# Reordering the head and the end of the last stage of a two-layer transformer kernel: shared gate and up first, projections on banks of their own, last norms in pairs

## The chip, the cores and the metric

The kernel runs on one core of one Trainium2 chip. The metric is the device time of one execution in microseconds; the number compared is the median of several executions. Five engines work side by side, each in its own program order, and wait for each other with semaphores: TensorE (PE, with its weight loads as PEld), VectorE (DVE), ScalarE (ACT), GpSimd (POOL) and SyncE (SP). SP issues most DMAs; POOL issues the indirect (gather and scatter) ones.

## The reference, cut to what matters

Two transformer layers on x of 2 x 1024 rows of 256 numbers, each an attention and a feed-forward part, with a layer norm behind every residual. The change touches only what follows the attention of layer 1:

```python
x = _layernorm(x + _L1_attn_ref(...))          # out = attention rows @ Wo.T + bo
x = _layernorm(x + _L1_ffn_ref(...))           # the result

def _L1_ffn_ref(x, gate_w, wg, wu, wd, sg, su, sd):
    scores = softmax(xf @ gate_w.T)            # 8 experts
    topk_w, topk_i = top_k(scores, 2)          # two experts for each row, weights normalised
    y = sum over the two experts of weight * ((silu(xf @ wg) * (xf @ wu)) @ wd)
    shared = silu(xf @ sg) * (xf @ su) @ sd
    return y + shared
```

## The kernel before, in words

The 2048 rows are held as four chunks of 512 rows (`NC` = 4, chunk `c` or `m`), each of four tiles of 128 rows (`CT` = 4). All data is 32-bit float in this stage. PSUM is `ps`, eight banks of 512 numbers per partition. Chunks 0 and 1 (batch row 0, called b = 0) are taken through projection, norm, gating logits and expert choice while the attention of layer 1 still runs (class `Route`); chunks 2 and 3 (b = 1) follow in `tail`.

Each engine's program of `tail` is a list of calls written out by hand; nothing reorders it. Its steps, by the names and lines that the profile shows:

- `project(m)` (L2206, 16 PE instructions): attention rows times Wo for chunk m. `summed(m)` on DVE (L2347) adds the residual; then come four row statistics (L320), their aggregation (L333), twelve small operations for one over the root of the variance (L336, L289 to L295, L338) and four applies (L345). The chunk's normalised rows then stand in `xres`, and `s_norm` rises.
- `turn(m)` (L2234, PE transposes), `keep_turned(m)` (ACT copy L2164), `logits(m)` (L463, 16 short PE instructions), `keep_logits(m)` (DVE L541).
- `gate_up(v)` (L2223, 8 PE instructions): half v % 2 of the shared gate and up products of chunk v // 2. `silu(v)` (ACT L2159), `multiplied(v)` (DVE L2360), `down(c)` (L2253), `accumulate(c)` (DVE L2369) complete the shared part.
- `send(b)` (POOL L2130, 16 indirect DMAs for each b) puts each row to its two experts' places in `sent`; SP loads the sorted rows back in five pieces (`load`, L2097: 1, 3, 5, 7 and 7 blocks of 128 rows). 23 blocks for each b, 46 in all, go through the block loop: `turn_block` (L2280), `gate_up_block` (L2294), `turn_hidden` (L2302), `down_block` (L2310) on PE, with ACT (L2174, L2189, L2181) and DVE (L2375, L2380) between them, and a store by SP (`made`, L2103).
- `fetch(b)` (POOL L2139, 16 indirect DMAs) brings the experts' rows back, `weigh(c)` (DVE L2389, 8 operations) adds them with their weights, the last norm of chunk c is made by `statistics` and `scaled` (which also applies), and SP stores it (`out`, L2120).

At the head of the tail PE waits (`bank_free`) until DVE has copied the last attention output from its bank (`take`, L1266) and then runs `project(2)`, `gate_up(0)`, `gate_up(1)`, `project(3)`, `turn(2)`, `logits(2)`, `down(0)`, `turn(3)`, `logits(3)`. Both projections use banks 6 and 7, where the attention output and the ranks stood. Ahead of that copy DVE runs `seat(0)` (L622 to L635, where `s_place` lets POOL begin its sends) and `weights(0)` (L587 to L589). At the end DVE norms each chunk by itself, statistics to apply, and ACT does nothing between its last silus.

## Time and profile before

| | us |
|---|---|
| median of 3 runs (709.55 to 715.89) | 713.04 |
| the profiled execution | 710.76 |
| its span, first to last instruction | 709.0 |
| busy in the span: PE / DVE / ACT / POOL | 636.8 / 391.4 / 407.7 / 234.7 |
| mean granted TensorE clock | 0.949 |
| the tail: from the end of attention (544.8) to the span's end | 164.2 |

PE is called busy for 90% of the span, but matmuls are pipelined, so this is no measure of how near it is to its limit. The tail has three stages with different limits: its head (544.8 to 577), the block loop (577 to 660) and its end (660 to 709). The views read are the chain of waits, which follows the work that ended last, the timeline, and windows that give each stage's granted clock (1.00 is 2.4 GHz, 0.50 is 1.2 GHz).

### The profile page before, as it was taken

What the parts mean: (1) busy time and instruction counts of PE and PEld (TensorE: products, weight loads), DVE (VectorE), ACT (ScalarE), POOL (GpSimd) and SP (SyncE); (2) the same over time, 40 slices, a digit from 0 to 9 for tenths busy, and PEclk for the clock granted to TensorE, in tenths of its full rate; (3) what the DMA queues carried; (4) which work ended last, traced back from release to release, by engine and by line L of the source; (5) the groups of instructions that cost most, each with busy time, mean ns of one, the idle gap of its engine ahead of it and who ended that gap; (6) DMA issues with size and microseconds to landing.
All of it is one profiled execution on the core that took longest, in us unless ns stands there. A gap on an engine that the chain in (4) does not pass through costs nothing.

```text
span 709.0 us, 11064 instructions
## 1 busy us (share of the span) xinstructions
PE 636.8 (90%) x3717; PEld 300.1 (42%) x3717; DVE 391.4 (55%) x999; ACT 407.7 (57%) x611; POOL 234.7 (33%) x255
## 2 busy tenths in 40 slices
PE   4998798999998979898988999999997989999981
PEld 1554522222332325444432222233432677878541
DVE  1478713533387597979751322337557754326577
ACT  0235685888777762525646888877776134555210
POOL 0002532433433321231462443342223705235440
PEclk9999597999999999999998999999999989999997
DMA  8600143222133678991235445445461254575331
GB/s 273 176 0 10 42 73 63 46 49 51 34 55 56 64 69 70 69 67 23 33 60 88 75 81 82 74 68 87 74 199 52 98 186 142 180 231 162 121 95 60
DMA packets 52073, 62.68 MB, mean 88 GB/s; under 512 B 10118, under 2 KB 38787, under 8 KB 51859
## 3 DMA queue, kind: packets, MB, share of 16 engines
q1 hardware_dynamic: 48939, 53.50, 40.2%
q0 software_dynamic: 3072, 8.39, 3.8%
q8 instruction: 34, 0.56, 0.3%
q14 instruction: 28, 0.23, 0.1%
HBM read 28.79 MB, written 18.35 MB: 66 GB/s over the span
## 4 chain that ended last, share of the span: by engine, by line
PE 59%; DVE 18%; SPq 8%; ACT 6%; issue 5%; DMA 3%; DVEq 0%; POOL 0%; ACTq 0%; POOLq 0%
PE ps L1361 16%; PE ps L1344 14%; PE ps L2294 5%; ACT probs L1428 3%; PE ps L2223 3%; PE ps L2310 2%; SPq L1056 2%; SPq L1081 2%; PE ps L1737 2%; PE ps L1724 2%; DVE stats L320 2%; DVE raw L1266 2%; PE ps L708 2%; PE ps L732 1%; PE ps L2253 1%
## 5 line engine op out<-in xcount | busy, mean ns | idle before, releaser
L1428 ACT ACTIVATE probs<-ps 128x1024 f32<-128x1024 f32 (+1 forms) x320 | 276.2, 962 | 67.5 <-PE ps L1344 67.2
L1344 PE MATMUL ps<-ops_mem 99*128 99x512 bf16 (+3 forms) x768 | 165.7, 338 | 13.0 <-issue 6.5
L1361 PE MATMUL ps<-probs,vstat 128*32 128x512 f32 (+3 forms) x1536 | 167.1, 507 | 6.5 <-DVE raw L1266 6.0
L1439 POOL TENSOR_SCALAR_AFFINE_SELECT probs<-probs 128x512 f32<-128x512 f32 x128 | 84.7, 662 | 210.4 <-ACT probs L1428 209.9
L1344 PEld LDWEIGHTS ps<-ops_mem 99*128 99x128 bf16 x768 | 58.4, 99 | 160.0 <-ACT probs L1428 86.5
L1266 DVE COPY raw<-ps 128x512 f32<-128x512 f32 x32 | 22.1, 691 | 143.2 <-PE ps L1361 143.2
L1361 PEld LDWEIGHTS ps<-probs,vstat 128*32 128x32 f32 x1536 | 31.2, 109 | 69.9 <-issue 47.8
L2294 PE MATMUL ps<-parts_mem 128*128 x184 | 49.0, 390 | 2.2 <-ACT parts_mem L2174 2.2
L2139 POOL DMA_INDIRECT yT<-made,w1qkv x32 | 31.0, 969 | 42.7 <-DMA made<-parts_mem 33.6
L2130 POOL DMA_INDIRECT sent<-xres,w1qkv x32 | 31.9, 997 | 33.1 <-DVE w1qkv L630 20.5
L883 POOL TENSOR_TENSOR parts_mem<-parts_mem 128x512 bf16<-128x512 f32 x12 | 13.8, 1157 | 70.5 <-DVE probs L952 57.5
L2380 DVE COPY parts_mem<-ps 128x128 f32<-128x128 f32 x46 | 13.4, 292 | 40.8 <-PE ps L2302 40.3
L2294 PEld LDWEIGHTS ps<-parts_mem 128*128 128x128 f32 x184 | 32.4, 196 | 5.4 <-issue 2.7
L1899 POOL TENSOR_TENSOR parts_mem<-probs,parts_mem 128x512 bf16<-128x512 f32 x16 | 18.5, 1166 | 46.9 <-ACT parts_mem L1865 46.9
L708 PE MATMUL ps<-yT,probs 128*128 128x512 f32 x48 | 26.6, 681 | 7.0 <-DMA yT<-in_xT 7.0
L812 ACT COPY ops_mem<-ps 128x512 f32<-128x512 f32 x12 | 7.0, 586 | 44.8 <-PE ps L732 44.8
L1737 PE MATMUL ps<-ops_mem,w1qkv 128*128 128x512 f32 x64 | 30.9, 605 | 0.0
L2310 PE MATMUL ps<-parts_mem 128*128 x92 | 27.9, 387 | 0.0
L2159 ACT ACTIVATE ops_mem<-ps 128x512 f32<-128x512 f32 x8 | 4.8, 598 | 39.8 <-PE ps L2223 39.8
L2181 ACT COPY parts_mem<-ps 128x256 f32<-128x256 f32 x46 | 17.1, 373 | 17.2 <-PE ps L2310 14.6
L1278 DVE TENSOR_TENSOR yT<-raw,den 128x512 f32<-128x512 f32 x32 | 26.3, 822 | 1.1
L1273 DVE STREAM_TRANSPOSE den<-raw 128x512 f32<-128x512 f32 x32 | 22.6, 708 | 4.5 <-DMA yT<-in_zeros 3.9
(216 smaller groups left out, 914.5 us busy)
## 6 DMA issues: line engine op xcount, KB each, us to landing
ops_mem<-parts_mem SPq DMA_DIRECT2D x276, 64.0 KB
sent<-in_zero_row SPq DMA_DIRECT2D x2, 2944.0 KB, 68.3
made<-parts_mem SPq DMA_DIRECT2D x46, 128.0 KB, 2.0
probs<-sent SPq DMA_DIRECT2D x4, 896.0 KB, 7.9
ops_mem<-parts_mem SPq DMA_DIRECT2D x66, 32.0 KB
yT<-in_xT SPq DMA_DIRECT2D x4, 512.0 KB, 7.9
xres<-in_x SPq DMA_DIRECT2D x1, 2048.0 KB, 14.4
parts_mem<-in_wgu SPq DMA_DIRECT2D x2, 1024.0 KB, 7.5
```

The costliest lines, as they stand in the source:

```text
L708: last = nc.tensor.matmul(ps[:, A + AT[m, n] % 2, :], w0qkv[:, kk, n * P:(n + 1) * P], xT0[:, kk, m * CH:(m + 1) * CH], start=kk == 0, sto ...
L1266: nc.vector.tensor_copy(raw[:, :], ps[:, AV, :]).then_inc(s_taken, 1)
L1278: nc.vector.tensor_tensor(yT[:, i, c * CH:(c + 1) * CH], raw[:, :], den[:, :], ALU.mult).then_inc(s_y, 1)
L1344: last = nc.tensor.matmul(ps[:, bank, o:o + CH - lo], kT[0:KDIM, buf, h if kh == GH else 0, kt * P:(kt + 1) * P], qT[0:KDIM, buf, h, c * C ...
L1361: last = nc.tensor.matmul(ps[32 * h:32 * h + 32, AV, lo:CH], vstat[:, i % 2, kt, h if kh == GH else 0, :], probs[:, s % PRING, h, 0:CH - l ...
L1428: nc.scalar.activation(o, banks, ACT.Exp, scale=score_scale).then_inc(s_exp, 1)
L1439: nc.gpsimd.affine_select(out=block_, in_=block_, compare_op=ALU.is_ge, fill=0.0, base=0, pattern=[[0, GH], [1, P]], channel_multiplier=-1 ...
L1737: last = nc.tensor.matmul(ps[:, A + n % 2, :], w1qkv[:, kk, n * P:(n + 1) * P], xT1[:, kk, :], start=kk == 0, stop=kk == 1)
L2130: nc.gpsimd.indirect_dma_start(out=sent[b], out_offset=bass.IndirectOffsetOnAxis(ap=place[:, b, k * TPB + t:k * TPB + t + 1], axis=0), in_ ...
L2139: nc.gpsimd.indirect_dma_start(out=back[:, b * TPB + t, k, :], out_offset=None, in_=made[b], in_offset=bass.IndirectOffsetOnAxis(ap=place[ ...
L2294: last = nc.tensor.matmul(ps[:, 2 + n % 2, 0:C], xTb[:, n % 2, kk, :], wgu[:, kk, bass.ds(at[n], C)], start=kk == 0, stop=kk == 1)
L2310: nc.tensor.matmul(ps[:, 6 + n % 2, 0:C], hTB[:, n % 2, :], wd[:, bass.ds(at[n], C)], start=True, stop=True).then_inc(s_pe_tail, 1)
```

## The change

It touches `tail` and one line of `Route`. PE begins the tail with `gate_up(0)`, ahead of the wait for the attention's bank; then both projections run, on banks of their own (6 and 7 for chunk 2, 4 and 5 for chunk 3), then `gate_up(1)`. DVE takes `weights(0)` from ahead of the copy of the last attention output to behind the second norm, and runs both sums and the products of the shared part between the norms in a new order. At the end the statistics of two chunks (0 and 1, then 2 and 3) are kept in two slots, and the aggregation and the twelve small operations are made once for both. Chunks 0, 1 and 2 are applied by ACT (`applied`, the existing `apply_norm`), chunk 3 by DVE; `s_ready` counts the pairs and the last apply.

```diff
                     self.seat(dve, 0)
-                    self.weights(dve, 0)
...
+            SUMS_AT = {2: 6, 3: 4}
...
                 for c in range(NC):
-                    sp.wait_ge(s_o, c + 1)
+                    sp.wait_ge(*((s_o, c + 1) if c < NC - 1 else (s_ready, 3)))
                     sp.dma_start(o[:, c * CT:(c + 1) * CT, :], x_of(c)).then_inc(s_stored, 16)
...
-                for v in range(2, 2 * NC):
+                def applied(c):
+                    act.wait_ge(s_ready, c // 2 + 1)
+                    apply_norm(x_of(c), accs[c], c % 2).then_inc(s_o, 1)
+
+                for v in range(2, 7):
                     silu(v)
+                applied(0)
+                applied(1)
+                silu(7)
+                applied(2)
...
-                    if m == 3:
-                        pe.wait_ge(s_dve_tail, dve_at["summed", 2])
                     for t in range(CT):
                         for g in range(NG // 2):
-                            last = nc.tensor.matmul(ps[:, 6 + t // 2, (t % 2) * C:(t % 2) * C + C],
+                            last = nc.tensor.matmul(ps[:, SUMS_AT[m] + t // 2, (t % 2) * C:(t % 2) * C + C],
...
+                pe.wait_ge(s_exp_w, 16 * len(expert_weights))
+                gate_up(0)
                 bank_free(pe)
                 route.seven(pe, route.RANKS + 1)
                 project(2)
-                pe.wait_ge(s_exp_w, 16 * len(expert_weights))
-                gate_up(0)
+                project(3)
                 gate_up(1)
-                project(3)
                 turn(2)
                 logits(2)
                 down(0)
...
+                def statistics(c):
+                    for t in range(CT):
+                        last = vec.bn_stats(stats[:, c % 2, t, :], accs[c][:, t, :])
+                    end.then(last)
+
+                def scaled(c):
+
+                    of = Norm(dve, 0, s_dve_end, accs[c], 0, 2)
+                    of.k.base = end.n
+                    of.k.then(of.statistics(1, accs[c]))
+                    of.scale()
+                    end.n += NORM_COUNT
+                    dve.sem_inc(s_ready, 1)
...
+                multiplied(0)
                 summed(2)
-                multiplied(0)
+                normed(2)
+                summed(3)
                 multiplied(1)
-                summed(3)
+                normed(3)
+                route.weights(dve, 0)
                 keep_logits(2)
                 accumulate(0)
                 keep_logits(3)
...
-                of = normalised(0, range(CT))
-                statistics(of)
-                scaled(of, 0)
+                statistics(0)
                 multiplied(2)
                 multiplied(3)
                 multiplied(4)
                 accumulate(1)
+                scaled(1)
                 multiplied(5)
-                of = normalised(1, range(CT))
-                statistics(of)
-                scaled(of, 1)
                 multiplied(6)
                 weigh(2)
                 accumulate(2)
+                statistics(2)
                 multiplied(7)
-                of = normalised(2, range(CT))
-                statistics(of)
-                scaled(of, 2)
                 weigh(3)
                 accumulate(3)
-                of = normalised(3, range(CT))
-                statistics(of)
-                scaled(of, 3)
+                scaled(3)
+                for t in range(CT):
+                    last = vec.tensor_scalar(x_of(3)[:, t, :], accs[3][:, t, :], mean_vars[:, 1, t, 0:1],
+                                             norm_small[:, 1, 1, t:t + 1], ALU.subtract, ALU.mult)
+                last.then_inc(s_ready, 1)
```

The first place is PE at the end of attention. Before (L609 are the ranks, L1361 the last attention product; `s_taken1` is DVE's copy of the attention output, `s_exp_w` the expert weights, `s_moe_xT` the transposed rows of a chunk):

```order
L609 MATMUL ps<-w1qkv,parts_mem 128x8 x8
L1361 MATMUL ps<-probs,vstat 32x128 [waits s_mask1,s_exp1]
L1361 MATMUL ps<-probs,vstat 32x128 x3
L2206 MATMUL ps<-wo,ops_mem 128x256 [waits s_yst1,s_evicted,s_taken1]
L2206 MATMUL ps<-wo,ops_mem 128x256 x7
L2223 MATMUL ps<-rope,parts_mem 128x512 [waits s_moe_xT,s_exp_w]
L2223 MATMUL ps<-rope,parts_mem 128x512 x3
L2223 MATMUL ps<-rope,parts_mem 128x512 [waits s_moe_xT]
L2223 MATMUL ps<-rope,parts_mem 128x512 x3
L2206 MATMUL ps<-wo,ops_mem 128x256 [waits s_dve_tail,s_last_yst]
L2206 MATMUL ps<-wo,ops_mem 128x256 x7
```

The same place of the changed kernel (L2230 is `gate_up`, L2213 `project`, L2240 `turn`):

```order
L608 MATMUL ps<-w1qkv,parts_mem 128x8 x8
L1360 MATMUL ps<-probs,vstat 32x128 [waits s_mask1,s_exp1]
L1360 MATMUL ps<-probs,vstat 32x128 x3
L2230 MATMUL ps<-rope,parts_mem 128x512 [waits s_moe_xT,s_exp_w]
L2230 MATMUL ps<-rope,parts_mem 128x512 x3
L2213 MATMUL ps<-wo,ops_mem 128x256 [waits s_yst1,s_evicted,s_taken1]
L2213 MATMUL ps<-wo,ops_mem 128x256 x7
L2213 MATMUL ps<-wo,ops_mem 128x256 [waits s_last_yst]
L2213 MATMUL ps<-wo,ops_mem 128x256 x7
L2230 MATMUL ps<-rope,parts_mem 128x512 [waits s_moe_xT]
L2230 MATMUL ps<-rope,parts_mem 128x512 x3
L2240 MATMUL ps<-ident,xres 128x128 [waits s_dve_tail,s_norm1]
```

One `gate_up` now stands between the attention's last product and the instruction that waits for `s_taken1`, and the second projection no longer waits for DVE's sum of the first (`s_dve_tail`).

The second place is DVE's end, from the product of the last half of chunk 3 on. Before (L2360 is `multiplied(7)`, L320 to L345 the norm of chunk 2, L2389 `weigh(3)`, L2369 `accumulate(3)`; the small operations between L333 and L345 are left out here, they are those of the norm):

```order
L2360 TENSOR_TENSOR ops_mem<-ops_mem,ps 128x512 [waits s_pe_tail,s_act_tail,s_dve_tail]
L320 BN_STATS stats<-vres 128x6 x4
L333 BN_AGGR mean_vars<-stats 128x2 [waits s_dve_end]
...
L345 TENSOR_SCALAR xres<-vres,mean_vars,norm_small 128x256 x3
L2389 SCALAR_TENSOR_TENSOR vres<-yT,w1qkv,xres 128x256 [waits s_back3]
...
L2369 TENSOR_TENSOR vres<-ps,vres 128x1024 [waits s_pe_tail,s_dve_end]
L320 BN_STATS stats<-vres 128x6 [waits s_dve_tail]
```

The same place of the changed kernel (L2406 is `statistics(2)`, L2369 `multiplied(7)`, L2398 `weigh(3)`, L2378 `accumulate(3)`, L2463 the apply of chunk 3):

```order
L2406 BN_STATS stats<-vres 128x6 [waits s_dve_tail]
L2406 BN_STATS stats<-vres 128x6 x3
L2369 TENSOR_TENSOR ops_mem<-ops_mem,ps 128x512 [waits s_pe_tail,s_act_tail,s_dve_end]
L2398 SCALAR_TENSOR_TENSOR vres<-yT,w1qkv,xres 128x256 [waits s_back3]
...
L2378 TENSOR_TENSOR vres<-ps,vres 128x1024 [waits s_pe_tail,s_dve_end]
L320 BN_STATS stats<-vres 128x6 [waits s_dve_tail]
L320 BN_STATS stats<-vres 128x6 x3
L333 BN_AGGR mean_vars<-stats 128x2 [waits s_dve_end]
L333 BN_AGGR mean_vars<-stats 128x2 x7
...
L2463 TENSOR_SCALAR xres<-vres,mean_vars,norm_small 128x256 [waits s_dve_end]
```

Between `multiplied(7)` and `weigh(3)` a whole norm with its apply is gone; the aggregation behind `accumulate(3)` has eight instructions for four, and the small operations behind it work on 8 numbers for 4.

The third place is ACT's end. Before, its program closes with six silus:

```order
L2181 COPY parts_mem<-ps 128x256 [waits s_made1,s_pe_tail]
L2159 ACTIVATE ops_mem<-ps 128x512 [waits s_dve_tail,s_pe_tail] x6
L76 UNCONDITIONAL_BRANCH
```

Of the changed kernel (L2160 is `silu`, L352 `apply_norm`):

```order
L2160 ACTIVATE ops_mem<-ps 128x512 [waits s_dve_tail,s_pe_tail] x5
L352 ACTIVATE xres<-vres,norm_small 128x256 [waits s_ready]
L352 ACTIVATE xres<-vres,norm_small 128x256 x3
L352 ACTIVATE xres<-vres,norm_small 128x256 [waits s_ready]
L352 ACTIVATE xres<-vres,norm_small 128x256 x3
L2160 ACTIVATE ops_mem<-ps 128x512 [waits s_dve_tail,s_pe_tail]
L352 ACTIVATE xres<-vres,norm_small 128x256 [waits s_ready]
L352 ACTIVATE xres<-vres,norm_small 128x256 x3
```

Twelve applies are added, eight of them ahead of the last silu and four behind it, and no load of a function table stands between them.

## Rows read from the trace of the kernel before

**Rows 1.** Chain that ended last, head of the tail: start us, us, engine, tile, line.

```profile
548.04 0.70 DVE raw L1266
548.79 5.18 PE ps L2206 x16
553.97 6.87 PE ps L2223 x16
560.83 3.45 PE ps L2206 x16
566.32 1.95 PE ps L463 x16
568.27 5.24 PE ps L2253 x16
```

**Rows 2.** Windows: stretch, length, busy PE, PEld, DVE, ACT, POOL, granted clock, DMA share, GB/s.

```profile
544.90:548.70 3.80, 0.00 (x0) 0.00 (x0) 3.39 (x15) 0.00 (x0) 1.14 (x1) 0.95 0.00 0
548.80:554.00 5.20, 5.20 (x17) 4.39 (x18) 3.56 (x5) 0.00 (x0) 4.10 (x4) 0.71 0.24 85
568.10:573.50 5.40, 5.40 (x20) 4.43 (x20) 2.79 (x14) 0.00 (x0) 0.52 (x1) 0.68 0.48 148
```

**Rows 3.** Timeline of DVE, head of the tail: start us, us, line, operation, idle before.

```profile
547.41 0.15 DVE L587 TENSOR_TENSOR w1qkv<-w1qkv 128x8 f32<-128x8 f32 x1
551.28 1.22 DVE L2409 TENSOR_TENSOR ops_mem<-yT 128x1024 f32<-128x1024 f32 x1
554.00 1.22 DVE L2347 TENSOR_TENSOR yT<-ps,xres 128x1024 f32<-128x1024 f32 x1 [1.50 <-PE ps L2206]
560.74 0.68 DVE L2360 TENSOR_TENSOR ops_mem<-ops_mem,ps 128x512 f32<-128x512 f32 x1
577.60 0.19 DVE L541 COPY w1qkv<-ps 128x32 f32<-128x32 f32 x1 [2.83 <-PE ps L463]
```

**Rows 4.** Timeline of POOL's sends and SP's first loads, and the first product of a block.

```profile
551.54 1.80 POOL L2130 DMA_INDIRECT sent<-xres,w1qkv  x1 [0.30 <-issue]
...
567.66 0.96 POOL L2130 DMA_INDIRECT sent<-xres,w1qkv  x1 [0.30 <-issue]
570.13 2.53 SPq L2097 DMA_DIRECT2D probs<-sent  x5
578.99 2.01 PE L2294 MATMUL ps<-parts_mem 128*128 x4 [1.01 <-ACT parts_mem L2174]
```

**Rows 5.** DMA issues by line: form, size of each, median us from issue to landing.

```profile
probs<-sent SPq DMA_DIRECT2D x2, 384.0 KB, 3.4
```

**Rows 6.** Timeline of PE, ACT, DVE and SP, end of the tail.

```profile
674.01 1.22 DVE L2369 TENSOR_TENSOR vres<-ps,vres 128x1024 f32<-128x1024 f32 x1 [2.13 <-PE ps L2253]
680.87 0.60 ACT L2159 ACTIVATE ops_mem<-ps 128x512 f32<-128x512 f32 x1 [2.84 <-PE ps L2223]
687.76 0.60 ACT L2159 ACTIVATE ops_mem<-ps 128x512 f32<-128x512 f32 x1 [6.29 <-PE ps L2223]
690.19 3.72 PE L2253 MATMUL ps<-parts_mem,ops_mem 128*128 128x256 f32 x16 [2.47 <-DVE ops_mem L2360]
695.49 1.66 DVE L2389 SCALAR_TENSOR_TENSOR vres<-yT,w1qkv,xres 128x256 f32<-128x256 f32 x4
698.90 1.22 DVE L2369 TENSOR_TENSOR vres<-ps,vres 128x1024 f32<-128x1024 f32 x1
701.71 0.38 DVE L333 BATCH_NORM_AGGREGATE mean_vars<-stats 128x2 f32<-128x6 f32 x4
702.12 0.17 DVE L336 TENSOR_SCALAR norm_small<-mean_vars 128x4 f32<-128x4 f32 x1
704.30 1.38 DVE L345 TENSOR_SCALAR xres<-vres,mean_vars,norm_small 128x256 f32<-128x256 f32 x4
```

**Rows 7.** Timeline of ACT, end of the first layer: applies of two chunks.

```profile
290.14 4.04 ACT L352 ACTIVATE xres<-yT,norm_small 128x256 f32<-128x256 f32 x8 [6.43 <-DVEq L1978]
```

**Rows 8.** The result's tile `out`: its four stores by SP.

```profile
DMA to landing us min/median/max: 2.9/2.9/3.7
```

More of the change, by code:

```diff
@@ L2068, in tail @@
             loop = range(NB_ALL + 2)
-            pe_at = counts([("project", 2), ("gate_up", 0), ("gate_up", 1), ("project", 3), ("turn", 2), ("logits", 2),
+            pe_at = counts([("gate_up", 0), ("project", 2), ("project", 3), ("gate_up", 1), ("turn", 2), ("logits", 2),
                             ("down", 0), ("turn", 3), ("logits", 3), ("block_x", 0)]
@@ L2078, in tail @@
                             + [("silu", v) for v in range(2, 2 * NC)])
-            dve_at = counts([("summed", 2), ("mul", 0), ("mul", 1), ("summed", 3), ("logits", 2), ("sum", 0), ("logits", 3)]
+            dve_at = counts([("mul", 0), ("summed", 2), ("summed", 3), ("mul", 1), ("logits", 2), ("sum", 0), ("logits", 3)]
                             + [key for n in loop for key in blocks(n, ("block_hT", -1), ("block_h", 0))]
@@ L2162, in keep_turned @@
                     act.wait_ge(s_pe_tail, pe_at["turn", m])
-                    bank = 4 if m == 2 else 6
+                    bank = SUMS_AT[m]
                     nc.scalar.copy(xTs[m], ps[:, bank:bank + 2, :]).then_inc(s_xT, 2)
@@ L2228, in turn @@
                     pe.wait_ge(s_norm, m + 1)
-                    if m == 3:
-                        pe.wait_ge(s_dve_tail, dve_at["summed", 3])
-                    bank = 4 if m == 2 else 6
+                    pe.wait_ge(s_dve_tail, dve_at["summed", m])
+                    bank = SUMS_AT[m]
                     for t in range(CT):
@@ L2239, in logits @@
                     pe.wait_ge(s_xT, 2 * (m + 1))
-                    route.logits(m, 4 if m == 2 else 6).then_inc(s_pe_tail, 1)
+                    route.logits(m, SUMS_AT[m]).then_inc(s_pe_tail, 1)
                 def down(c):
@@ L2300, in turn_hidden @@
                     if n == 0:
-                        pe.wait_ge(s_dve_tail, dve_at["logits", 2])
+                        pe.wait_ge(s_dve_tail, dve_at["logits", 3])
                     nc.tensor.transpose(ps[:, 4 + n % 2, 0:INNER], hB[:, n % 2, :], ident[:, :]).then_inc(s_pe_tail, 1)
@@ L2306, in down_block @@
                     if n == 0:
-                        pe.wait_ge(s_dve_tail, dve_at["logits", 3])
+                        pe.wait_ge(s_dve_tail, dve_at["logits", 2])
                     if n >= 2:
@@ L2346, in summed, with normed @@
                     dve.wait_ge(route.s_xb, FIRST + m + 1)
-                    vec.tensor_tensor(y_sums[m % 2], ps[:, 6:8, :].rearrange("p k (t n) -> p (k t) n", n=C), x_of(m),
+                    lo = SUMS_AT[m]
+                    vec.tensor_tensor(y_sums[m % 2], ps[:, lo:lo + 2, :].rearrange("p k (t n) -> p (k t) n", n=C), x_of(m),
                                       ALU.add).then_inc(s_dve_tail, 1)
+                def normed(m):
                     dve.wait_ge(s_dve_tail, dve_at["summed", m])
@@ L2363, in keep_logits @@
                     dve.wait_ge(s_pe_tail, pe_at["logits", m])
-                    route.keep_logits(m, 4 if m == 2 else 6).then_inc(s_dve_tail, 1)
+                    route.keep_logits(m, SUMS_AT[m]).then_inc(s_dve_tail, 1)
                 def accumulate(c):
@@ L2393, in weigh @@
                         end.then(last)
-                def normalised(c, tiles):
-                    of = Norm(dve, 0, s_dve_end, accs[c], 1, 1, tiles)
+                def statistics(c):
[4 more added lines that the diff above has]
+                    of = Norm(dve, 0, s_dve_end, accs[c], 0, 2)
                     of.k.base = end.n
-                    return of
-                def statistics(of):
-                    of.k.then(of.statistics(0, of.w))
-                def scaled(of, c):
+                    of.k.then(of.statistics(1, accs[c]))
                     of.scale()
                     end.n += NORM_COUNT
-                    of.apply(x_of(c)).then_inc(s_o, 1)
+                    dve.sem_inc(s_ready, 1)
                 vec.tensor_tensor(last_yst, y_of(3, 0), y_of(3, 1), ALU.add).then_inc(route.s_last_yst, 1)
+                multiplied(0)
                 summed(2)
-                multiplied(0)
+                normed(2)
+                summed(3)
                 multiplied(1)
-                summed(3)
+                normed(3)
+                route.weights(dve, 0)
                 keep_logits(2)
```

1 line of the change is left out of this document (added).

## The prediction

> **What bounds the kernel now.** I read the chain of waits first: it says which instruction ended last at each point, and so where a saved microsecond counts. At the head of the tail it runs through DVE's copy of the last attention output and then almost only through PE: both projections, two halves of gate and up, the sparse logits, the shared down product [rows 1]. The windows add what the chain hides. PE does nothing from 544.9 to 548.7, and behind this gap the granted clock is 0.71 on the mean: `project(2)` takes 5.18 where `project(3)`, the same 16 instructions, takes 3.45 [rows 1, 2]. The clock is low again (0.68) in `down(0)`, behind the wait for ACT's copy and the sparse logits. In the block loop, 577 to 660, PE sets the pace and the change touches nothing. At the end the reader should see DVE alone: between 687.8 and 705.7 its pieces follow one another, the norm of chunk 2 standing between the last product and `weigh(3)`, and PE's last product comes long before [rows 6]. So two stages can give time, the head and the end, and they are added up apart, both in the clock times of before.
>
> **The head, step by step.** `gate_up(0)` is half of 6.87, 3.44 [rows 1]. It starts at 544.9, where PE has been busy, so I price it at full clock: it ends at 548.3. Its weights and rows are taken as there, since SP loaded them during attention. `weights(0)` starts on DVE at 547.41 and the copy behind it at 548.04 [rows 1, 3], so moving it brings the copy forward by 0.63: it runs 547.4 to 548.1 and is hidden under `gate_up(0)`. Uncovered it would cost PE those 0.7. `project(2)` then runs 548.3 to 551.8 with no gap ahead of it, at 3.45. `project(3)` needs DVE's sum of the attention rows (L2409), 551.28 + 1.22 - 0.63 = 551.9 [rows 3], so it has almost no wait, and has no wait for DVE's first sum, its banks being its own: it ends at 555.3, `gate_up(1)` at 558.8.
>
> What is late next is the norm. DVE ends L2409 at 551.9, takes `multiplied(0)` (0.68 and a gap of 0.04) and starts the sum of chunk 2 at 552.6; sum and norm took 560.74 - 554.00 = 6.74 from start to the next operation [rows 3], with the last apply about 0.1 over it, so the rows are there at 559.5. PE has waited 0.7 by then and starts `turn(2)` at about 559.6. Before, it started where `project(3)` ended, 560.83 + 3.45 = 564.28 [rows 1]. **The head gains 4.7, less 0.1 for picking up the wait: 4.6.** Of it 3.44 is the idle gap filled, 1.73 the slow clock of `project(2)` avoided, and 0.6 the new wait given back.
>
> Everything behind is taken over with its old length: transposes, ACT's copy, logits, `down(0)` at the low clock (5.24), so `keep_logits(3)` moves from 577.60 to 573.0. Chunk 3's norm is then no bound: sum 559.4, `multiplied(1)` 0.7, the rest of 6.74, rows at about 567, while PE comes to `turn(3)` at 568.9. `weights(0)` behind it costs 0.6 under PE's `down(0)`. Were `down(0)` at full clock, PE would be 1.8 further on, but that buys little: the first blocks come from the sends, which the change does not move. POOL's sends run back to back until 567.66, SP issues the five loads from 570.13, about 0.5 each, and a piece of 384 KB lands 3.4 after issue [rows 4, 5]: the second piece is there at 570.6 + 3.4 = 574.0, and PE's first block product stands behind the transposes of that piece. With the gain it starts at 578.99 - 4.6 = 574.4, with 0.4 to spare. So 4.6 is also close to the most that the head can give. Later sends, loads, stores and fetches hang on the block loop and shift with it.
>
> **The end, step by step.** From the start of an `accumulate` to the aggregation 701.71 - 698.90 = 2.81; four aggregations 702.12 - 701.71 = 0.41, so eight 0.82; the small operations 704.30 - 702.12 = 2.18, and I keep that for twice the numbers, since 4 or 8 numbers are nothing beside an instruction's fixed time; four applies on DVE 1.38; four on ACT half of 4.04 [rows 6, 7]. The first pair: 674.01 + 2.81 + 0.82 + 2.18 = 679.8, then `multiplied(5)` to 680.5, just before PE wants it (`gate_up(6)` ends at about 680.7). The eight ACT applies (4.1) fit between the silu that ends at 681.5 and the last one at 687.76 [rows 6]; without that cover they would delay `multiplied(7)`.
>
> `multiplied(6)` now follows its silu to 682.2, `weigh(2)` takes 698.90 - 695.49 = 3.41, sum and statistics of chunk 2 2.81: 688.4. The last silu ends then too (687.76 + 0.60), so `multiplied(7)` ends at 689.1. PE's last product starts at 689.2 where it was 690.19 and takes 3.72: 692.9; `weigh(3)` ends before, 692.5. Then 692.9 + 2.81 + 0.82 + 2.18 = 698.7. DVE's applies end at 700.1, ACT's at 700.8 with a pickup. SP stores chunk 2 first and chunk 3 some 0.4 behind, at about 701.2, against 705.7 (704.30 + 1.38) before: 4.5 earlier. But two stores are now in flight together. A store lands after 2.9 at best and 3.7 at worst [rows 8]; from below the second costs nothing more, from above it waits out the first (2.9 more). I take the 3.7, the row of a store with other transfers beside it, 0.8 more, and round down for the pickups: **the end gains 3.6.**
>
> On those applies a rule of the Trainium skill speaks against the change: "ScalarE: Activation LUTs", section "Rules for kernel authors", has adding and multiplying on VectorE, not ScalarE. The rows agree on the price: 0.51 each on ACT, 0.35 on DVE [rows 6, 7]. By the rule DVE would apply chunks 2 and 3 in 2.76, with the last store at about 701.5 for 701.2. I don't follow it, because ACT has nothing else to do there.
>
> **Sum.** 4.6 + 3.6 = 8.2. The profiled execution is 709.0 of span and 1.8 around it, 710.76; less 8.2 it is 702.6. It lies 2.3 under the median of the runs, which less 8.2 would be 704.8. I give 704.0, between the two and nearer to the median.
>
> **Rivals.** (a) *The clock is low already in `gate_up(0)`.* Short rank products and a narrow last attention product precede it. For it: behind the logits, also short, the clock fell [rows 2]. Against: until 548.7 it was 0.95 even with PE idle. Price: 1.7 on `gate_up(0)` as on `project(2)`, of which 0.7 goes into the wait for the norm; the norm of chunk 2 moves by 1.1 with the sum. Gain 3.5 + 3.6 = 7.1: 703.7 of the profiled time, 705.9 of the median.
>
> (b) *The two last stores pass one after the other.* Second landing 2.9 later in place of 0.8: the end gives 1.5, the sum 6.1, 706.9 of the median. The same comes out if ACT's four applies at the end take much longer than the 2.0 of the row.
>
> (c) *The head gives nothing*, because the first blocks wait for their rows after all. Then 3.6 is left: 709.4. Against it: SP's loads leave by the sends alone, and 5.0 lie between the landing of the second piece and the first product of before.
>
> (d) *Slower: the sends are stretched.* One of POOL's sixteen took 1.80, the others about 0.96; it is the one that ran beside L2409, which reads two operands from SBUF [rows 3, 4]. DVE's work now lies closer under the sends. A stretched send is 0.84 later for all behind it. At six of them the head's gain is gone, at ten (8.4) the end's too; if all other fifteen were stretched, 12.6, the kernel ends 4.4 later: 717.4. Against: in before DVE ran a whole norm beside the sends, and only the one was slow; the change adds no such operation. The Trainium skill, "SBUF — State Buffer", section "Who interferes with whom", says that a VectorE instruction with two SBUF inputs contends with GpSimd's reads; by that rule, with L2409 alone of this kind, one send stays slow, and the trace agrees.
>
> **Chances.** The forecast 0.60, (a) 0.13, (b) 0.14, (c) 0.05, (d) 0.04, and 0.04 for a small loss that I don't see. The forecast's own range: a head of 3.7 to 5.4 and an end of 3.0 to 4.4 from the profiled time or the median, 700.5 to 706.5. The range with the rivals (a) and (b) and part of (c): 699.5 to 708.5. One per cent, about what a measurement of this kernel can tell from no change, is 7.1, so the line lies at 705.9, close above the forecast: of the forecast four fifths fall under it, of (a) and (b) a third. Faster 0.57, same 0.38, slower 0.05.
>
> **What would show it.** Head: PE without a gap from 544.8 to about 558.8, both projections near 3.5, a gap under 1 ahead of `turn(2)`, the first block product at 574.4 (after 575.5 speaks for (a), after 578 for (c), with sends longer than 1 for (d)). `down(0)` near 5.2; at 3.5 the first product still starts no earlier than 574. End: a norm of the pair from statistics to small operations about 4.5, `weigh(3)` right behind `multiplied(7)`, the last four ACT applies near 2.0, out's last store issued 9.1 before its old time and landing 3 to 3.8 later; over 5 is (b). The forecast is wrong if the head's first product moves by less than 3 or the end, from the last block's store on, shortens by less than 2.5.

## The result and the profile after

The changed kernel takes 708.71 us (median of 22 runs) where the kernel before, run beside it as often, takes 715.59. The ratio is 0.9911, with a 95% interval of 0.9891 to 0.9932: about 6.4 us faster, and by the bound of one per cent named in the prediction no more than "within 1%". The forecast was 8.2 us and 704.0; 708.71 lies 0.2 above the top of the range. A good half of the 4.7 above the forecast is the starting point, since the three runs shown of before had a median of 713.04 and the 22 runs 715.59; 1.3 is gain between the medians that did not come (6.9 for 8.2), and 0.8 is where the forecast was placed.

Whole spans can't be set side by side, since the tail starts anywhere between 544.8 and 556.9 us in the profiles of this study, though nothing ahead of it was changed but the place of `weights(0)` and, in e5, of the ranks. The tail itself can, counted from the end of the last attention product:

| us | before | after | after, profiled twice more (e8, e11) | forecast |
|---|---|---|---|---|
| to the first block product | 34.16 | 30.98 | 30.99 and 31.00 | 29.6 |
| block loop, from there to gate_up(2) | 81.06 | 81.63 | 81.10 and 83.61 | 81.1 |
| end, from gate_up(2) to the span's end | 48.97 | 45.84 | 45.91 and 45.85 | 45.4 |
| tail | 164.2 | 158.4 | 158.0 and 160.5 | 156.0 |

Head and end repeat within 0.1 us: **the head gives 3.2 of the 4.6 forecast, the end 3.1 of 3.6.** The loop, where the change touches nothing, differs by 2.5 us between profiles of the same kernel, so its 0.6 here is no effect of the change.

The head first, in the chain that ended last (start us, us, engine, tile, line; L2240 is `turn`, L463 the logits, L2259 `down`, L2300 the first block product), as [rows 1] of before:

```profile
559.53 1.06 DVE xres L345 x3
560.63 1.11 PE ps L2240 x8
561.82 1.02 ACT ops_mem L2165
562.88 3.06 PE ps L463 x16
565.94 5.78 PE ps L2259 x16
...
577.21 2.07 PE ps L2300 x4
```

The start went as planned: the chain now passes through DVE's norm, and `turn(2)` starts 14.40 behind the attention's end (546.23) where it was 19.29. But the sparse logits of chunk 2 take 3.06, which were 1.95, and `down(0)` 5.78, which was 5.24. The windows (stretch, length, busy PE, PEld, DVE, ACT, POOL, granted clock, DMA share, GB/s) show why, against [rows 2]:

```profile
546.20:549.70 3.50, 3.50 (x13) 1.57 (x10) 3.16 (x13) 0.00 (x0) 0.75 (x1) 1.00 0.00 0
549.70:556.90 7.20, 7.20 (x34) 6.05 (x34) 6.88 (x15) 0.60 (x1) 5.39 (x6) 1.00 0.26 91
562.88:565.94 3.06, 3.06 (x17) 3.06 (x17) 2.60 (x16) 0.00 (x0) 2.15 (x4) 0.60 0.26 91
565.94:571.72 5.78, 5.78 (x19) 4.68 (x19) 2.43 (x11) 0.00 (x0) 2.75 (x3) 0.62 0.25 91
```

`gate_up(0)` and both projections have the full clock, 1.00, where `project(2)` had 0.71. The logits and `down(0)` have 0.60 and 0.62: the low clock is not gone, it stands further back.

The end, in the timelines of ACT, DVE and SP (start us, us, engine and line, operation, idle before and its releaser), against [rows 6]:

```profile
680.15 4.03 ACT L352 ACTIVATE xres<-vres,norm_small 128x256 f32<-128x256 f32 x8
...
687.38 0.69 DVE L2369 TENSOR_TENSOR ops_mem<-ops_mem,ps 128x512 f32<-128x512 f32 x1 [0.41 <-DVE stats L2406]
687.98 1.67 DVE L2398 SCALAR_TENSOR_TENSOR vres<-yT,w1qkv,xres 128x256 f32<-128x256 f32 x4
...
694.76 0.64 DVE L333 BATCH_NORM_AGGREGATE mean_vars<-stats 128x2 f32<-128x6 f32 x8
...
697.45 0.17 DVE L338 SCALAR_TENSOR_TENSOR norm_small<-mean_vars,norm_small 128x8 f32<-128x8 f32 x1
697.71 2.08 ACT L352 ACTIVATE xres<-vres,norm_small 128x256 f32<-128x256 f32 x4 [10.42 <-DVEq L2416]
698.12 1.38 DVE L2463 TENSOR_SCALAR xres<-vres,mean_vars,norm_small 128x256 f32<-128x256 f32 x4 [0.50 <-DVE norm_small L338]
699.81 0.93 SPq L2121 DMA_DIRECT2D out<-xres  x2
```

`weigh(3)` (L2398) follows `multiplied(7)` at once, one norm serves two chunks, and ACT's four applies take 2.08. Two stores leave 0.4 apart, the last at 700.23. Their landing, in the view of the tile `out`, against [rows 8]:

```profile
DMA to landing us min/median/max: 2.9/2.9/4.0
```

The span ends 4.45 behind the last store's issue; before it was 3.32.

### The profile page after: what moved, and what is told of

It reads as the page before. It is cut to its first block, busy times and chain, and to the rows that moved or that the text cites. A ratio compares the mean times of both kernels' runs of the same rounds, so it can differ in the third digit from the quotient of the medians.

```text
span 704.7 us, 11043 instructions
## 1 busy us (share of the span) xinstructions
PE 639.4 (91%) x3717; PEld 300.3 (43%) x3717; DVE 383.4 (54%) x965; ACT 413.4 (59%) x623; POOL 233.2 (33%) x255
## 4 chain that ended last, share of the span: by engine, by line
PE 61%; DVE 15%; SPq 8%; ACT 7%; issue 5%; DMA 3%; POOL 0%; DVEq 0%; ACTq 0%; POOLq 0%
PE ps L1360 16%; PE ps L1343 14%; PE ps L2300 5%; ACT probs L1427 3%; PE ps L2230 3%; PE ps L1736 3%; PE ps L2316 2%; PE ps L2259 2%; SPq L1055 2%; SPq L1080 2%; DVE raw L1265 2%; PE ps L707 2%; DVE stats L320 2%; PE ps L1723 2%; ACT xres L352 1%
## 5 line engine op out<-in xcount | busy, mean ns | idle before, releaser
L2300 PE MATMUL ps<-parts_mem 128*128 x184 | 49.0, 390 | 2.8 <-ACT parts_mem L2175 2.8
L1736 PE MATMUL ps<-ops_mem,w1qkv 128*128 128x512 f32 x64 | 36.1, 693 | 0.2
L2389 DVE COPY parts_mem<-ps 128x128 f32<-128x128 f32 x46 | 13.4, 292 | 41.4 <-PE ps L2308 41.1
L2300 PEld LDWEIGHTS ps<-parts_mem 128*128 128x128 f32 x184 | 32.5, 197 | 5.9 <-issue 3.2
L2182 ACT COPY parts_mem<-ps 128x256 f32<-128x256 f32 x46 | 17.1, 372 | 17.9 <-PE ps L2316 14.9
L1277 DVE TENSOR_TENSOR yT<-raw,den 128x512 f32<-128x512 f32 x32 | 26.3, 821 | 1.1
L2190 ACT ACTIVATE parts_mem<-ps 128x128 f32<-128x128 f32 x46 | 12.8, 278 | 20.7 <-PE ps L2300 20.7
L2160 ACT ACTIVATE ops_mem<-ps 128x512 f32<-128x512 f32 x8 | 4.8, 597 | 34.3 <-PE ps L2230 34.3
```

Source lines behind the costliest of these rows:

```text
L1277: nc.vector.tensor_tensor(yT[:, i, c * CH:(c + 1) * CH], raw[:, :], den[:, :], ALU.mult).then_inc(s_y, 1)
L1736: last = nc.tensor.matmul(ps[:, A + n % 2, :], w1qkv[:, kk, n * P:(n + 1) * P], xT1[:, kk, :], start=kk == 0, stop=kk == 1)
L2300: last = nc.tensor.matmul(ps[:, 2 + n % 2, 0:C], xTb[:, n % 2, kk, :], wgu[:, kk, bass.ds(at[n], C)], start=kk == 0, stop=kk == 1)
```

## The experiments

All kernels but those of e2, e10 and e12 start from the changed one, and all compute the whole result; the filler products of some are extra work whose result is not used. Where no chain is quoted, a step's length runs from its first instruction's start to its last one's end; by this, `down(0)` took 5.39 before and 5.92 after.

**e1, the head alone.** The end of before is put back.

```diff
-                statistics(0)
+                of = normalised(0, range(CT))
+                statistics(of)
+                scaled(of, 0)
...
-                scaled(3)
...
+                scaled(of, 3)
```

> The kernel before with the head of the change alone (shared gate and up first, banks of its own for chunk 3, DVE's new order of sums, products and norms, weights(0) behind the second norm); the end as before. Theory A (the head's gain is 3.2, because the slow clock that project(2) had has only moved into logits(2) and down(0)): from the end of attention to the first block product about 31.0, where before has 34.2 and my forecast 29.6; ratio about 0.9955. Theory B (the head gains the forecast 4.6 and the clock of the one profiled execution was bad luck): 29.6, ratio about 0.9935. From the start of gate_up(2) to the span's end 48.9 by both, as before.

**e2, the end alone.** The head of before with the new end (the same diff the other way round).

> The kernel before with the end of the change alone (statistics in pairs, ACT applies chunks 0 to 2, last store on s_ready); the head as before. If the two parts add: from the start of gate_up(2) to the span's end 45.9 as in the changed kernel, against 48.9; ratio 1 - 3.1/713 = 0.9957. If the end alone gives the forecast 3.6: 45.3, ratio 0.995. If the parts help or hinder each other, this and the head alone don't multiply to the 0.991 of the whole change.

e1 came to 0.9955 of before (0.9923 to 0.9987), first block product at 31.00, end 48.95; e2 to 0.9980 (0.9952 to 1.0009), first block product at 33.61, end 45.84. In the traces each part gives what it gives in the whole, 3.2 and 3.1, and neither disturbs the other. In the time this is not shown for the end: e2's interval holds 1 as well as the 0.9957 expected, and the product of the two ratios, 0.9935, is short of the whole change's 0.9911 by less than the intervals allow. In e1 the low clock lies again over logits(2) (2.54) and `down(0)` (6.47). In e2, which has the head of before, it lies in one stretch over the end of the gap and `project(2)` (6.33), and `down(0)` takes 3.70: the order of before pays for its low clock at either place. Here it pays 2.6 (6.33 for 3.72), 0.5 less than in the profile of before, and its first block product comes 0.55 earlier.

**e3, no thin work in a row.** `down(0)` goes ahead of the logits that wait for ACT's copy.

```diff
                 turn(2)
+                down(0)
                 logits(2)
-                down(0)
```

> The changed kernel with down(0) ahead of logits(2) on PE (nothing needs those logits before those of chunk 3): PE works on the product while ACT copies the turned rows, and the sparse logits come later. Theory A (PE's slow clock holds the head): down(0) near 3.5 for 5.8, and the first block product moves up until the second piece of loaded rows bounds it, from 6.4 behind SP's first load to about 4.3: 2.1 gained on the changed kernel, ratio to before about 0.988. Rival C (the loads already bound the head): down(0) may be faster, but the first block product stays 6.4 behind SP's first load; ratio 0.991, as the change.

**e4, the wait filled.** Two products of 128x256 stand in PE's wait for ACT's copy.

```diff
+                def fill(n):
+                    for k in range(n):
+                        nc.tensor.matmul(ps[:, k % 2, 0:256], ident[:, :], xTs[0][:, 0, 0:256], start=True, stop=True)
...
                 turn(2)
+                fill(2)
                 logits(2)
                 down(0)
```

> The changed kernel with two extra products of 256 columns (0.86 at full clock, result unused) on PE between turn(2) and logits(2), where PE waits 1.1 for ACT's copy; nothing else is moved. If PE's standing still there lowers the clock (theory A in its narrow form): logits(2) near 1.95 and down(0) near 3.5 for 3.1 and 5.8, first block product up to 2.1 earlier, ratio about 0.988. If the sparse logits themselves lower it: the clock falls at the same place or one step later, down(0) stays above 5, ratio 0.991. If the loads bound the head (rival C): ratio 0.991 whatever the clock.

Both keep the full clock over logits(2) (1.85 and 1.95) and `down(0)` (3.72 and 3.70), and both have their first block product at 28.9 (28.96, 28.91), 2.1 earlier than the changed kernel. Ratios: e3 0.9899 (0.9855 to 0.9942), e4 0.9862 (0.9808 to 0.9916); both intervals hold the changed kernel's 0.9911, so the 2.1 is shown by the traces alone. So the 1.6 us of longer logits and `down(0)` is the clock's. But e3 does not do without the low clock either. It comes later, over logits(3), the same 16 instructions for chunk 3, which take 3.58 for 1.95:

```profile
580.74 3.58 PE L463 MATMUL ps<-gatew,ops_mem 128*128 128x8 f32 x16 [1.16 <-ACT ops_mem L2165]
```

The granted clock is 0.50 from 23.2 to 33.4 behind the attention's end there. It costs the head nothing, because PE still waits 0.42 for the loaded rows ahead of the first block product. What bounds the head then is to be seen in e4's chain (start us, us, engine, tile, line):

```profile
565.70 0.80 POOL sent L2131
...
566.97 2.39 DMA sent<-xres,w1qkv
...
569.82 3.42 DMA probs<-sent
...
573.28 0.69 PE ps L2291 x2
573.97 1.71 PE ps L2305 x4
```

The chain is no longer PE's: POOL's last send, its landing, SP's load of the rows and their landing lead to the first product. This is the cap that the prediction worked out from [rows 4, 5], and e3's chain is the same.

**e5, the sends earlier.** e3, and the ranks of the attention's last step moved a step ahead on PE.

```diff
-                        elif route and s:
+                        elif route and not s:
                             route.rank_first(pe)
```

> The kernel of e3_down_first with one more edit: on PE the ranks of batch row 0 are counted one attention product earlier, so that DVE's seat(0), and with it POOL's first send, comes about 1.3 earlier. Theory D (in e3 and e4 the head is bounded by sends and loads, 28.9 from the end of attention to the first block product): SP's first load goes from 24.5 to about 23.2 behind the end of attention and the first block product from 28.9 to about 27.6; the ratio falls by 0.002 from that of e3. Rival E (something else holds the first product at 28.9, such as ACT's copy behind the logits of chunk 3): the loads come earlier, the product stays at 28.9 to 28.5.

The ranks moved by less than hoped: SP's first load came at 24.16 for 24.54 in e3, and the first block product at 28.50 for 28.96, so the head followed the loads as far as they moved. Ratio 0.9908 (0.9864 to 0.9952). The expected rival E allowed 28.5 too, but the chain of e5 runs through the last send, its landing and the load, as e4's does. That the sends are the next bound is borne out; the forecast of how much earlier they could start was not.

**e6, gate_up(0) back behind project(2).** The idle gap is open again. Banks and DVE's order stay as changed, but for `multiplied(0)`, which goes back behind the norm of chunk 2 (not shown below).

```diff
-                pe.wait_ge(s_exp_w, 16 * len(expert_weights))
-                gate_up(0)
                 bank_free(pe)
                 route.seven(pe, route.RANKS + 1)
                 project(2)
+                pe.wait_ge(s_exp_w, 16 * len(expert_weights))
+                gate_up(0)
                 project(3)
```

> The changed kernel with one part undone: project(2) is again the first thing that PE does behind the wait for DVE's copy, and gate_up(0) follows it (DVE's product of it again behind the norm of chunk 2); the banks, the end and all else as changed. If the gain of the head is the idle gap filled: PE idle for 3.3 behind attention, project(2) slow (5.2), turn(2) at about 18.9 and the first block product at about 33.5 behind the end of attention, 2.5 behind the changed kernel, all of its gain; ratio about 0.995. If the banks of their own and DVE's order carry the gain: first block product 31 to 32.

First block product at 33.28, ratio 0.9950 (0.9912 to 0.9988). So 2.3 of the head's gain hangs on `gate_up(0)` in the gap. The low clock lies over the end of the gap and `project(2)` (6.63), and `turn(2)` starts at 20.09; e2, with the old head and the low clock at the same place, has its first block product at 33.61, so banks and DVE's order give 0.3 between them. But logits(2) and `down(0)` are back at 1.95 and 3.70, behind the very same transposes and the same wait for ACT. So these do not bring the clock down by themselves.

**e8 and e11, the changed kernel again**, without an edit.

> The changed kernel once more, for a second profile. If the slow clock of 6.8 over logits(2) and down(0) belongs to the program: logits(2) over 2.4, down(0) over 5.5, first block product 31.0 behind the end of attention. If it is chance: another place of the slow stretch, and a first block product anywhere from 28.9 to 31.5. The end 45.84 in either case.

> The changed kernel itself beside e9 on the same chip. Ratio to before 0.991; first block product 31.0 behind the attention's end, low clock in one stretch of 6.8 over logits(2) and down(0), end 45.8. By the theory of the clock it lies 3.4 us behind e9; if e9 is not at least 1.5 us ahead of it, the gains seen in e9's own trace do not reach the time.

The low stretch over logits(2) and `down(0)` began 17.3 and 17.6 behind the attention's end, as in the first profile (17.3) and in e1 (17.8) and e7 (17.1): it belongs to this order of steps. e11's ratio is 0.9929 (0.9898 to 0.9960).

**e10 and e12, only the clock.** The kernel before, all steps in their old order, with the eight products of `gate_up(0)` made once more in the idle gap.

```diff
+                pe.wait_ge(s_exp_w, 16 * len(expert_weights))
+                pe.wait_ge(s_xT, 2)
+                for m, w in enumerate((sg, su)):
+                    for kk in range(2):
+                        nc.tensor.matmul(ps[:, m, :], w[:, kk, 0:P], xTs[0][:, kk, :], start=kk == 0, stop=kk == 1)
                 bank_free(pe)
                 route.seven(pe, route.RANKS + 1)
                 project(2)
-                pe.wait_ge(s_exp_w, 16 * len(expert_weights))
                 gate_up(0)
```

> The kernel before, with the eight products of gate_up(0) made once more in the idle gap between the attention's end and project(2) (their result is overwritten by gate_up(0) itself). Nothing else differs, so every step behind has its old work and its old order. If the low clock only moves to the next thin stretch (theory from the changed kernel): project(2) 3.6 in place of 5.2, then 6.8 us of low clock over logits(2) and down(0), down(0) 5.4 to 6.5, and the first block product 33.3 to 34.0 behind the attention's end (34.16 before). If a filled gap saves the low clock altogether (as the prediction had it): down(0) no slower than before and the first block product at 32.5 or earlier.

> The kernel of e10 a second time, timed: the kernel before with gate_up(0)'s products made once more in the idle gap. e10 kept full clock from the attention's end to the first block product, though the transposes, the wait for ScalarE's copy and the sparse logits stand there as in the changed kernel. If that belongs to the order of the steps, it comes again: project(2) 3.7, down(0) 3.7, first block product 31.0, and the ratio to before is that of the 3.1 us saved, 0.9956, the same as of the changed kernel's head alone (0.9955). If it was the chance of where the clock's stretches fell, a low stretch lies over logits(2) or down(0) this time, and the first block product at 32.5 to 34.0, with a ratio of 0.998 or more.

The theory that the low clock only moves on to the next thin stretch falls here. The chain of e10 (L2206 `project`, L2253 `down`, L2298 the first block product):

```profile
553.09 3.72 PE ps L2206 x16
...
569.16 1.95 PE ps L463 x16
571.11 3.56 PE ps L2253 x16
...
580.15 1.21 PE ps L2298 x2
```

and its windows, with the columns as above:

```profile
553.10:556.80 3.70, 3.70 (x17) 3.29 (x18) 3.56 (x5) 0.00 (x0) 2.90 (x3) 1.00 0.30 106
569.10:571.10 2.00, 1.94 (x17) 1.94 (x18) 1.72 (x11) 0.01 (x1) 1.46 (x2) 1.00 0.31 113
571.10:574.70 3.60, 3.60 (x19) 3.14 (x19) 2.79 (x13) 0.00 (x0) 1.42 (x2) 1.00 0.23 83
```

The clock is 1.00 throughout. `project(2)` is 1.46 shorter than before and `down(0)` 1.69, together 3.15, and the first block product comes at 31.02 for 34.16, 3.14 earlier. e12 repeats it (31.01), with a ratio of 0.9957 (0.9926 to 0.9987): **eight products that compute nothing new give the old head what the whole reordering gives** (e1: 0.9955). The Trainium skill, "TensorE: Matmul & The Clock Gate", section "HAM oscillation — how this bites in real kernels", tells of the throttle coming back in waits for DMAs and advises ordering a thin loop so that the engine stays warm. e10 agrees for the idle gap, and e6 and e2 show its price. Whether a wait as short as ACT's copy decides it, the runs don't say: filling it kept the clock up in e4, and in e2, e6, e10 and e12 it stands unfilled and the clock stays up too.

**e7, DVE applies chunk 2 too**, as the rule of the Trainium skill on ScalarE that the prediction weighed would have it.

```diff
...
                 silu(7)
-                applied(2)
...
-                for t in range(CT):
-                    last = vec.tensor_scalar(x_of(3)[:, t, :], ...
-                last.then_inc(s_ready, 1)
+                for c in (2, 3):
+                    for t in range(CT):
+                        last = vec.tensor_scalar(x_of(c)[:, t, :], ...
+                    last.then_inc(s_ready, 1)
```

> The changed kernel with chunk 2 applied by DVE, ahead of chunk 3, in place of ACT (chunks 0 and 1 stay with ACT). By the rows: eight applies on DVE are 2.76 behind the small operations, where ACT's four take 2.1 and DVE's four 1.4 side by side; the store of chunk 2 leaves 0.7 earlier, that of chunk 3 about 0.7 later, and less of the two stores lies together: from the start of gate_up(2) to the span's end 45.8 to 46.3, against 45.84. Over 46.5 would mean that ACT's help is worth more than the sum said; under 45.5 that two stores together cost most of the 1.1 that the end gave back.

DVE and SP at the end of e7:

```profile
702.35 2.67 DVE L2463 TENSOR_SCALAR xres<-vres,mean_vars,norm_small 128x256 f32<-128x256 f32 x8 [0.50 <-DVE norm_small L338]
703.76 1.67 SPq L2121 DMA_DIRECT2D out<-xres  x2
```

The last store is issued 0.6 later than in the changed kernel (41.98 for 41.39 behind gate_up(2)), but 1.3 behind the other, and the span ends 3.56 behind it instead of 4.45. The end takes 45.55, 0.3 less. In the time (0.9907, 0.9868 to 0.9947) that can't be told from the changed kernel. ACT's help was worth nothing: it brought the last store forward by 0.6 and put off the one before it by 0.3. It is the earlier one that the end follows: from its issue to the span's end it is 4.86 here and 4.87 in the changed kernel (699.81 and 704.68).

**e9, everything that helped.** e4's head; at the end no separate semaphore instruction behind the second pair's norm (ACT waits on the norm's own count), ACT applies two tiles of chunk 2, DVE the other two and then chunk 3.

```diff
...
-                    dve.sem_inc(s_ready, 1)
+                    if c == 1:
+                        dve.sem_inc(s_ready, 1)
...
+                        act.wait_ge(s_dve_end, END_AT)
+                        for t in range(2):
...
+                for c, tiles in ((2, range(2, CT)), (3, range(CT))):
+                    for t in tiles:
```

> The changed kernel with the two filler products (128x256, result unused) between turn(2) and logits(2), and a new end: the last pair has no separate semaphore instruction on VectorE, ScalarE waits on the norm's own count, and the applies are split: ScalarE two tiles of chunk 2, VectorE the other two and then the four of chunk 3. Theory: the two stores that leave 0.4 apart cost 1.1 of landing, and the 0.50 of idle time ahead of VectorE's apply belongs to the separate semaphore instruction. Then VectorE applies without a gap (2.0 for six tiles), chunk 2's store leaves about 0.8 ahead of chunk 3's, the last store is issued about 0.6 earlier than in the changed kernel (40.8 behind the start of the first gate and up of chunk 1) and the end takes about 44.5, for 45.84. Head as in the run with the filler: first block product 28.9 behind the attention's end. Together 3.4 less than the changed kernel, ratio 0.985 to before. Rival for the end: the landing is set by both stores' bytes together wherever they are issued within 1 us; then the last lands 4.2 behind its issue and the end takes 45.2. Rival for the gap: it is the apply's wait for the small operations, and stays at 0.5.

The end of e9:

```profile
705.54 0.17 DVE L338 SCALAR_TENSOR_TENSOR norm_small<-mean_vars,norm_small 128x8 f32<-128x8 f32 x1
705.74 1.09 ACT L2205 ACTIVATE xres<-vres,norm_small 128x256 f32<-128x256 f32 x2 [10.36 <-DVE norm_small L338]
705.74 2.03 DVE L2482 TENSOR_SCALAR xres<-vres,mean_vars,norm_small 128x256 f32<-128x256 f32 x6
706.86 1.31 SPq L2125 DMA_DIRECT2D out<-xres  x2
```

The 0.50 ahead of DVE's apply is gone, so it belonged to the separate semaphore instruction; e7, where DVE applies chunk 2 first as here, still has it. The stores leave 0.9 apart and the span ends 3.93 behind the last; the end takes 44.79 for 45.84, and the first block product comes at 28.82. The end lies between the theory's 44.5 and the rival's 45.2, and in kind the rival is borne out, that the two stores' landing goes by both together, wherever within 1 us the second is issued: from the first one's issue to the span's end it is 4.87 again, as in e2, e8 and e11. The end gained 1.05, as much as chunk 2's store left earlier (39.92 behind gate_up(2) for 40.97). By these two rows e9 is 3.2 us ahead of the changed kernel. The times say less: median 709.71 beside e11's 711.37, 1.7 less, ratios 0.9912 (0.9880 to 0.9943) and 0.9929 (0.9898 to 0.9960). The intervals overlap: the sign fits, but neither it nor the size is shown. Two things stand against it: the loop (82.49 here, 81.1 at its shortest) and the 12 us by which the tail's start varies. Part of the loop's loss has a cause: with the faster head PE waits for the loads, and the low clock that stands over the first blocks in every profile lasts 6.8 us in e4 and e9 for 3.4 in the changed kernel; by the starts of PE's blocks, e4's lead of 2.1 is down to 1.2 by the fourth block, 7 us into the loop. Whether e4 or e9 beats the changed kernel in time stays open.

## Why the prediction was right or wrong, point by point

**gate_up(0) at the full clock, no gap, both projections at 3.45: right.** `project(2)` starts 3.47 behind the attention's end, both take 3.62 and 3.72, and rival (a) fell: the granted clock was 1.00 from the start.

**turn(2) at 14.8: right, 0.4 better.** PE waits 0.18 for the norm, not 0.7. The sum put DVE's instructions end to end, but they overlap a little: `multiplied(0)` starts at 553.16, while the sum ahead of it runs to 553.24, and the next sum at 553.76, while `multiplied(0)` runs to 553.84.

**"Everything behind is taken over with its old length": wrong, and it is the step that failed.** From `turn(2)` to the first block product it took 14.87 before and takes 16.58. Of these 1.71, logits(2) are 1.11 and `down(0)` 0.54. The term behind it is "1.73 the slow clock of project(2) avoided". With e10's lengths at full clock (1.95, 3.56, and 3.72 for `project(2)`) the books read so: the head of before paid 1.46 + 1.69 = 3.15 to the low clock, the changed head pays 1.11 in the logits and 2.22 in `down(0)`, 3.33. In sum nothing was avoided. The whole gain of the head is the reordering's: at full clock, by this estimate, e10's old order and the new one would differ by 31.02 - (30.98 - 3.33) = 3.4, which is `gate_up(0)` in the gap (3.44); of this the loads would let 2.1 through. That e10's gain (3.14) and the head's (3.18) are of one size is chance: the one is clock, the other work put into the gap. The prediction counted the low clock as a fixed loss of the steps where it lay, and took one of them off; it is granted anew in every arrangement.

**"Were down(0) at full clock ... that buys little", the loads allow 574.0: right on the cap, wrong on what was to be had.** With logits and `down(0)` at full clock e4 has its first block product 2.1 earlier. The cap is there, at 28.9 where the prediction's 574.0 and the 0.4 make about 29.2 to 29.6, and e5 shows that it moves with the sends. But with PE 1.4 later than forecast the head didn't reach it, and rival (c) was not the cause: in the changed kernel's chain no load stands between the norm and the first block product.

**The end's steps: right.** Shifted by the 1.2 us that the loop ends earlier, `multiplied(7)`, the last product, the pair's norm and the last store each come within 0.25 of the forecast; the norm of two chunks takes 5.67 from the start of `accumulate(3)` for 5.81, eight aggregations 0.67 for 0.82, the small operations on 8 numbers 2.19 for 2.18. The last store is issued 4.26 earlier for 4.5.

**Landing 0.8 more: mis-sized.** It is 1.13 more (4.45 for 3.32; 4.0 in the view of `out`, where 3 to 3.8 was foretold). Rival (b), one store behind the other at 2.9 more, fell, but the price of two stores together is real. The sum counted it from the last store, at a fixed size. In all six profiles that end with two stores the span ends 4.86 or 4.87 behind the issue of the first of the two, with the second 0.4, 0.9 or 1.3 behind it. The rule of the Trainium skill on ScalarE that was set aside would have been 0.3 better by the trace (e7), because the first of the two stores leaves 0.3 earlier: DVE's four applies of chunk 2 take 1.4, where ACT's take 2.1.

**Rival (d), stretched sends: it went the other way.** The send of 1.80 [rows 4] is one of 1.16 now. From the timelines of DVE and POOL:

```profile
551.29 0.69 DVE L1277 TENSOR_TENSOR yT<-raw,den 128x512 f32<-128x512 f32 x1
551.66 1.16 POOL L2131 DMA_INDIRECT sent<-xres,w1qkv  x1 [0.30 <-issue]
552.02 1.22 DVE L2418 TENSOR_TENSOR ops_mem<-yT 128x1024 f32<-128x1024 f32 x1
```

One send is slowed, but by 0.2, not by 0.84, and the sixteen end 23.07 behind the attention for 23.79. This is why the cap lies a little earlier than forecast. All 14 profiles agree: with the old place of `weights(0)` (before, e2, e10, e12) the slow send takes 1.80 or 1.81, with the new one (the other ten) 1.15 or 1.16. The Trainium skill, "SBUF — State Buffer", section "Who interferes with whom", led to expect a slowed send, and the trace agrees that there is one. But the prediction's "with L2409 alone of this kind" misreads it. L1278 (L1277 in the changed kernel) has two SBUF operands too, and in before it ran beside a send that was not slowed:

```profile
550.27 0.96 POOL L2130 DMA_INDIRECT sent<-xres,w1qkv  x1 [0.31 <-issue]
550.55 0.69 DVE L1278 TENSOR_TENSOR yT<-raw,den 128x512 f32<-128x512 f32 x1
```

In these rows a send is slowed when it starts while such an instruction runs, and not when it was there first: in before 0.96 of L2409 was left and the send took 0.84 more, in the changed kernel 0.32 of L1277 and 0.2 more. By this reading the size goes by where DVE stands when a send starts, which moving `weights(0)` shifted by 0.65; no run tests it by itself.

**The base.** From 704.0 to 708.71 is 4.7: 2.55 because 22 runs of before have a median of 715.59 and not 713.04, 0.8 because the forecast was placed under the median less the sum, towards the profiled execution, and 1.3 because the gain is 6.9 between the medians and not 8.2 (by the traces, 3.2 of the head and 3.1 of the end, it is 6.3). The profiled execution of before (710.76) was one of its faster ones.

## What to carry to other kernels

Price the low clock again for every new arrangement: list the stretches at 0.50 in the old one, and don't book one as saved because its gap is filled, until a run shows that the steps behind keep their length. Before a reordering that fills a gap of TensorE, try useless products in it: here eight of them gave as much as the reordering, and two more in a later wait took the new order to its next bound. At the end of a kernel count the last stores' landing along with their issue: here the span ended 4.87 behind the issue of the first of two that left within 1.3 us, where it ended 3.32 behind one alone, so the store to bring forward was the first of the two.

## What the runs showed of the hardware that was not expected

- The same transposes, wait of 1.16 and sparse logits of chunk 2 stand in e2, e6, e10, e12 and in the changed kernel. In the first four the granted clock stays 1.00 over the logits, in all five profiles with the changed order (after, e1, e7, e8, e11) it falls there. What decides this the runs don't settle.
- A separate semaphore instruction on VectorE behind a chain of small operations delayed its next instruction by 0.50 (0.03 without it).
- The span's end lies behind the last store's issue by 3.32 when the store is alone, 3.56, 3.93 and 4.45 when another was issued 1.3, 0.9 and 0.4 ahead of it. Behind the issue of that other one it lies by 4.86 or 4.87 each time.
